# The last pair's expert chunks ahead of the last batch's values and sums, in an attention kernel with a mixture of experts behind it

## The chip, the cores and the metric

The kernel runs on one core of a Trainium2 chip. The metric is the device time of one execution in microseconds (us), the median of several. A core has a matrix engine (TensorE, PE in the rows; PEld is its weight load), a vector engine (VectorE, DVE), an engine for activation functions (ScalarE, ACT), GpSimd (POOL) and a sync engine (SyncE, SP), which here issues nearly all DMA transfers. Each engine runs its own list of instructions in order, and waits on semaphores where one needs what another has made. A wait therefore also holds up everything that stands behind it in that engine's list.

## The reference, cut to what matters

```python
x = x + attn(layernorm(x))        # x: (2, 2048, 256), 16 heads of 16
x = x + ffn(layernorm(x))
# attn, for each of the 32 (sequence, head) pairs:
cos   = l2norm(q) @ l2norm(k).T                       # 2048 x 2048
score = (1 + arccos(clip(cos))) ** -3.2
n_r, n_c = score.sum(-1), score.sum(-2)
probs = row_normalised(score / n_r / n_c);  out = probs @ v
# ffn: 16 routed experts (top 2 by softmax), 2 shared ones
s = softmax(u @ centroids.T + expert_biases);  g = top 2 of s
out = u + sum_e g[e] * (u @ Wr[e].T + br[e]) + (u @ (Ws[0] + Ws[1]).T + bs[0] + bs[1]) / 2
```

## The kernel before

The program has three blocks, one after the other, and each begins only when every engine has ended its list of the one before.

**Block 1** (lines 234 to 555) normalises the rows and makes the queries, keys and values.

**Block 2** (lines 689 to 1194) is the attention of all 32 heads and, beside it, side work. A head has two *batches* of 8 key tiles (BT = 8, 128 keys each against 2048 queries), so there are NB = 64 batches, n = 0 to 63. The loop runs in *periods* k of four batches m = 0 to 3, with n = 4k + m; the last period, LAST = 15, is written out without a loop. For each batch the matrix engine makes the cosines twice (`clip` and `mult`), the vector engine clips and multiplies them, and ScalarE runs the long chain of logarithm, sigmoid, arctangent, logarithm and exponential (`logs`, `halves`, `angles`, `scores`). X holds two batches; batch n uses the half X[:, n % 2]. When the exponentials of four key tiles are there, the vector engine's `values` (lines 951 and 953) divides the values v of these tiles by their column sums. It does so twice for each batch, four tiles at a time. The matrix engine's `add` (line 824) then multiplies the scores with these scaled values and accumulates in `ps_sum`, 8 calls of 8 recorded matmuls for a batch. After the second batch of a head the vector engine copies the sums out (`evac`, line 1085) and SyncE stores them to `head_out` (line 776). Block 2 can't end before this store of the last head has landed, nor before the last store of finished rows (line 749).

The side work, from period SIDE = 8 on, finishes the first sequence: each period takes one *pair* of row tiles (2 x 128 rows) through the output projection (m = 0), normalisation (m = 1), choice of experts (m = 2) and the experts. The expert weights lie in DRAM as NC = 9 *chunks* c = 0 to 8, each with two experts (512 KB; the last has one matrix, 256 KB). SyncE loads them into a ring of three buffers, `w_ring` (`side_chunk`, line 698): the load of chunk c waits until the vector engine has gathered chunk c - 3. For a chunk the matrix engine multiplies each of the two row tiles (h = 0, 1) by the chunk's weights (line 840, and 843 for the biases in the last one) into one of two PSUM banks, and the vector engine weights and adds the two experts onto the row tile, one operation for each (`side_gather`, line 1049, and 1045 for the last chunk). `CHUNKS = {2: (0, 4), 3: (4, NC)}` places chunks 0 to 3 at m = 2 and 4 to 8 at m = 3. In every batch, `emit` puts the side work behind the batch's own work.

Since no batch follows batch 63, SyncE also loads in batch 63 all nine chunks for block 3 into the half of X that batch 62 has left (line 767, the *preloads*), once the sums of batch 62 are made (line 765).

**Block 3** (lines 1271 to 1585) does the second sequence's projection and experts, 16 row tiles, with the preloaded weights. It starts with loads of the head sums (line 1282), a chain of small vector operations (lines 1458 to 1462), a store and a load of the row scales (lines 1303 and 1292), and then runs on the matrix engine.

The order in batch 63 before the change:

```
SyncE:   wait for the sums of batch 62; 9 preloads; wait for evac, store head_out; load chunks 7 and 8; store rows
TensorE: add(63, 0..7); chunks 4..8
VectorE: values(63) twice; evac; gather chunks 4..8
```

Of the kernel before, what the change touches and what calls it, by code (L numbers as in the profile page):

```python
# [5 lines left out]
def pre_ln_arccos_attention_moe_kernel(nc, x, w_qkv, b_qkv, w_out, b_out, centroids, expert_biases,  # L6
# [13 lines left out]
    P = 128  # L20
# [5 lines left out]
    NB = 2 * NH  # L26
# [14 lines left out]
    out_rows = out.rearrange("b s d -> (b s) d")  # L41
# [6 lines left out]
    NE = NR + 1  # L48
# [5 lines left out]
    with ctx:  # L54
# [630 lines left out]
        def has(k, m):  # L685

            return not (isinstance(k, int) and 4 * k + m >= NB)

        with nc.Block() as block:
            @block.sync  # L690
            def _(sp):
                def side_chunk(k, c):

                    if c >= 3 or not isinstance(k, int) or k > SIDE:

                        hold(sp, side_e_ok, (k - SIDE) * 2 * NE + (4 * (c - 2) if c >= 3 else (-6, -2, 0)[c]))
                    wide = D if c == NC - 1 else 2 * D
                    sp.dma_start(w_ring[c % 3][:, :, 0:wide], expert_w[c, :, :, 0:wide]).then_inc(side_w[c % 3], 16)

                def side_rows(k):  # L700

                    t2 = k - SIDE
                    if not isinstance(k, int) or k > SIDE:
                        hold(sp, side_u_ps, t2)
                        hold(sp, side_out, t2 * 16)
                    q = bass.ds((t2 % 2) * 2 * P, 2 * P)
                    for c in range(KC):
                        sp.dma_start(side_raw[:, c, :], head_out[c * 8:(c + 1) * 8, bass.ds(t2 // 2, 1), 0:HD, q].rearrange(
                            "h o r s -> (h o) r s")).then_inc(side_in, 16)
                        sp.dma_start(side_scale[:, c, :],  # L710
                                     row_scale[c * 8:(c + 1) * 8, bass.ds(t2 // 2, 1), q].broadcast_to(
                                         [8, HD, 2 * P])).then_inc(side_in, 16)
                    sp.dma_start(rows2[:, :, :], x_rows[bass.ds(t2 * 2 * P, 2 * P), :].rearrange(
                        "(j p) d -> p j d", p=P)).then_inc(side_in, 16)

                def side_before(k, m):
                    if m == 0 and isinstance(k, int) and k == SIDE:

                        sp.wait_ge(head_stored, H * 16)

                        sp.wait_ge(et_out, NE * 16)
                        for dst, r in ((side_den, HD), (side_nrow, HD + 1)):
                            sp.dma_start(dst, head_out[0:H, :, r, :].rearrange("h j s -> (h j) s")
                                         ).then_inc(side_sums, 16)
                        sp.wait_ge(side_scl_ok, 1)
                        sp.dma_start(row_scale[0:H, :, :].rearrange("h j s -> (h j) s"), side_scl
                                     ).then_inc(side_scl_out, 16)
                        sp.wait_ge(side_scl_out, 16)
                        for c in range(3):
                            side_chunk(k, c)  # L730
                    if m == 0:
                        side_rows(k)

                def side_chunks(k, m):
                    if m == 2:
                        for c in range(3, 7):
                            side_chunk(k, c)
                    if m == 3:
                        for c in range(7, NC):
                            side_chunk(k, c)  # L740

                def side_after(k, m):
                    side_chunks(k, m)
                    if m == 3:
                        if not (isinstance(k, int) and k == LAST):
                            for c in range(3):
                                side_chunk(k + 1, c)
                        hold(sp, side_e_ok, (k - SIDE + 1) * 2 * NE)
                        sp.dma_start(out_rows[bass.ds((k - SIDE) * 2 * P, 2 * P), :].rearrange(
                            "(j p) d -> p j d", p=P), rows2[:, :, :]).then_inc(side_out, 16)  # L750

                def emit(k, m, beside):
                    n = 4 * k + m
                    if beside == "tail":
                        side_before(k, m)
                    if beside == "weights":
                        if isinstance(k, int) and k == 0:
                            for e, dst in enumerate((e_nat[:, :, :], e_other)):
                                sp.dma_start(dst, Ws[e].rearrange("(c p) d -> p c d", p=P)).then_inc(en_in, 16)
                        else:  # L760
                            sp.dma_start(e_nat[:, :, :], Wr[bass.ds(4 * (k - 1) + m, 1), :, :].rearrange(
                                "o (c p) d -> p (o c) d", p=P)).then_inc(en_in, 16)
                    if isinstance(k, int) and n == NB - 1:

                        sp.wait_ge(sum_ps, (NB - 1) * BT)
                        for c in range(NC):
                            sp.dma_start(we_t[c], expert_w[c, :, :, 0:D if c == NC - 1 else 2 * D]).then_inc(t_in, 16)
                    if m % 2 == 0:
                        if has(k, m + 4):

                            hold(sp, cos_ok, mults(n + 1, BT - 1))
                            load_stacks(sp, k, m // 2 + 2)
                    else:
                        head = 2 * k + m // 2
                        hold(sp, sum_ok, head + 1)
                        sp.dma_start(head_out[bass.ds(head, 1)].rearrange("o j r s -> (o j r) s"),
                                     evac[:, :]).then_inc(head_stored, 16)
                    if beside == "weights":

                        hold(sp, et_ok, expert(k, m) + 1)  # L780
                        if isinstance(k, int) and k == 0:
                            dst = expert_w[NC - 1, :, :, 0:D]
                        else:
                            dst = expert_w[bass.ds(2 * (k - 1) + m // 2, 1), :, :, m % 2 * D:(m % 2 + 1) * D].rearrange(
                                "o p k n -> (o p) k n")
                        sp.dma_start(dst, e_t).then_inc(et_out, 16)
                    if beside == "tail":
                        side_after(k, m)

                periods(sp, emit)  # L790
                sp.wait_ge(head_stored, NH * 16)
                sp.wait_ge(side_out, KT // 2 * 16)

            @block.tensor
            def _(pe):
# [93 lines left out]
                    mm.then_inc(et_ps, 1)  # L889

                def emit(k, m, beside):
                    if m % 2 == 0 and has(k, m + 2):

                        pe.wait_ge(stack_in, (2 * k + m // 2 + 2) * LOADS)
                    if has(k, m + 1):
                        mult(k, m + 1, 0)
                    for i in range(BT):
                        add(k, m, i)
                    if has(k, m + 1):
                        for i in range(1, BT):  # L900
                            mult(k, m + 1, i)
                    if has(k, m + 2):
                        for i in range(BT):
                            clip(k, m + 2, i)
                    if beside == "weights":
                        weights(k, m)
                    if beside == "tail":
                        side_work(k, m)
                        side_chunks(k, *CHUNKS.get(m, (0, 0)))

# [9 lines left out]
            def _(dve):  # L920
# [151 lines left out]
                                            1.0 / NS if shared else 1.0, None, ALU.mult).then_inc(et_ok, 1)  # L1072

                def emit(k, m, beside):
                    for piece in range(len(EXP_PIECES)):
                        values(k, m, piece)
                    if has(k, m + 1):
# [13 lines left out]
                    if beside == "tail":  # L1091
                        if m == 0 and isinstance(k, int) and k == SIDE:
                            side_scales()
                            assert steps[0] == SCALE_STEPS
                        elif m == 0:
                            steps[0] = SCALE_STEPS + (k - SIDE) * PAIR_STEPS
                        side_work(k, m)
                        side_gather(k, *CHUNKS.get(m, (0, 0)))
                        if m == 3 and isinstance(k, int) and k == SIDE:
                            assert steps[0] == SCALE_STEPS + PAIR_STEPS  # L1100

# [509 lines left out]
```

## Time and profile before

| | |
|---|---|
| median of 3 runs | 5336.46 us (5336.09 to 5336.95) |
| the profiled execution's own time | 5337.28 us |
| its span, first to last instruction | 5335.6 us |
| ScalarE busy in the span | 4923.4 us, 92% |
| VectorE busy | 3274.6 us, 61% |
| TensorE matmuls busy | 3097.5 us, 58% |
| end of ScalarE's work in block 2 | 4995.0 us from the start |
| first instruction of block 3 | 5019.48 us from the start |

The profile is one execution on the chip. Its page gives the busy time of each engine, the DMA queues and the chain of work that ended last; the trace behind it gives each instruction with its start. Busy time is an average over stages that have different limits, so for a change in a stage of about 40 us one reads the instructions of this stage, in order of time.

### The profile page before, as it was taken

The page shows a single profiled execution, that of the slowest core. Times are in us where ns is not written, and L with a number is a line of the kernel's source. Part 1 is how long each engine was busy: PE and PEld are TensorE (multiplying, and loading weights), DVE is VectorE, ACT ScalarE, POOL GpSimd, SP SyncE. Part 2 cuts the span into 40 slices and gives each one's busy share as a digit, 9 for nine tenths or more (in the row PEclk, how much of TensorE's full clock was granted, in tenths as well). Part 3 has the DMA queues.
Part 4 walks back from the last instruction along what each step waited for, and adds up shares of the span by engine and source line. Part 5 has one row for each costly group of instructions (what it writes and reads, how often), then busy time and mean ns, then how long its engine had stood idle before and what let it go on. Part 6 is the DMA issues. An engine that isn't in the chain of part 4 may idle for free. (4 is left out here: it accounts for less than half of the span.)

```text
span 5335.6 us, 38170 instructions
## 1 busy us (share of the span) xinstructions
PE 3097.5 (58%) x10678; PEld 796.3 (15%) x10678; DVE 3274.6 (61%) x3861; ACT 4923.4 (92%) x2159; POOL 1808.4 (34%) x545
## 2 busy tenths in 40 slices
PE   7635565554444555444546657565655656565699
PEld 4200010000000000000001102111111111111244
DVE  7735665556545565545657676666767576666466
ACT  5799999999999999999989999999999999999521
POOL 0224433444334443334424443344333443334000
PEclk9866655667866656667566857686777668576799
DMA  2100000000000000000000101010010101010200
GB/s 87 63 8 14 18 14 14 14 18 18 14 18 16 12 10 10 6 6 10 12 29 24 36 10 52 2 51 10 30 32 24 36 10 51 7 47 2 82 28 16
DMA packets 71843, 128.14 MB, mean 24 GB/s; under 512 B 9654, under 2 KB 46937, under 8 KB 71706
## 3 DMA queue, kind: packets, MB, share of 16 engines
q1 hardware_dynamic: 70554, 122.50, 7.3%
q0 software_dynamic: 1152, 4.19, 0.3%
q14 instruction: 98, 0.80, 0.1%
q8 instruction: 39, 0.64, 0.0%
HBM read 96.77 MB, written 29.88 MB: 24 GB/s over the span
## 5 line engine op out<-in xcount | busy, mean ns | idle before, releaser
L1114 POOL TENSOR_TENSOR X<-X 128x2048 f32<-128x2048 f32 x504 | 1799.9, 3608 | 3001.3 <-DVE X L928 3001.3
L799 PE MATMUL psum<-stacks 128*128 128x512 bf16 x4096 | 1749.5, 524 | 1397.4 <-DVE X L942 1021.4
L942 DVE TENSOR_TENSOR X<-psum,X 128x1024 f32<-128x1024 f32 x1024 | 1194.3, 1218 | 1057.8 <-ACT X L1146 1046.5
L928 DVE TENSOR_SCALAR X<-psum 128x1024 f32<-128x1024 f32 x1024 | 1186.0, 1215 | 16.6 <-PE psum L799 13.9
L1168 ACT ACTIVATE X<-X 128x2048 f32<-128x2048 f32 x512 | 969.9, 1895 | 6.9
L1146 ACT ACTIVATE X<-X 128x4096 f32<-128x4096 f32 x256 | 904.8, 3604 | 0.7
L1138 ACT ACTIVATE X<-X,consts 128x8192 f32<-128x8192 f32 x128 | 903.7, 7107 | 0.0
L1154 ACT ACTIVATE X<-X 128x4096 f32<-128x4096 f32 (+1 forms) x192 | 897.8, 4739 | 2.7 <-DVE X L942 2.7
L1162 ACT ACTIVATE X<-X,consts 128x16384 f32<-128x16384 f32 x64 | 892.8, 13951 | 0.8
L824 PE MATMUL psum<-X,vp 128*32 128x512 f32 x4096 | 569.2, 715 | 474.1 <-DVE vp L953 473.8
L799 PEld LDWEIGHTS psum<-stacks 128*128 128x128 bf16 x4096 | 260.0, 105 | 2885.0 <-DVE X L942 1847.7
L951 DVE RECIPROCAL vp<-ncol 128x4 f32<-128x4 f32 x128 | 23.0, 180 | 580.2 <-ACT X L1168 542.2
L824 PEld LDWEIGHTS psum<-X,vp 128*32 128x32 f32 x4096 | 140.3, 129 | 885.8 <-issue 532.2
L840 PE MATMUL psum<-V,u_t 128*128 128x512 f32 (+1 forms) x576 | 255.7, 603 | 0.0
L1378 PE MATMUL psum<-X 128*128 128x512 f32 (+1 forms) x576 | 246.4, 578 | 0.0
L1049 DVE SCALAR_TENSOR_TENSOR rows<-psum,gate,rows 128x256 f32<-128x256 f32 x256 | 123.9, 484 | 115.2 <-PE psum L840 110.6
L1545 DVE SCALAR_TENSOR_TENSOR X<-psum,X 128x256 f32<-128x256 f32 x240 | 104.5, 479 | 75.9 <-PE psum L1378 70.9
L840 PEld LDWEIGHTS psum<-V,u_t 128*128 128x128 f32 x576 | 115.4, 203 | 136.5 <-issue 109.0
L1378 PEld LDWEIGHTS psum<-X 128*128 128x128 f32 x576 | 106.5, 191 | 112.5 <-issue 98.4
L953 DVE TENSOR_TENSOR vp<-V,vp 128x64 f32<-128x64 f32 x128 | 105.8, 826 | 19.4 <-DVE vp L951 18.6
L523 PE MATMUL psum<-X 128*128 128x512 f32 (+1 forms) x256 | 101.8, 521 | 0.7 <-ACT X L324 0.7
L1168 ACT ACTIVATION_READ_ACCUMULATOR X<-X 128x1 f32 x512 | 95.4, 186 | 0.0
(165 smaller groups left out, 1347.4 us busy)
## 6 DMA issues: line engine op xcount, KB each, us to landing
V<-expert_w SPq DMA_DIRECT2D x64, 512.0 KB, 3.6
stacks<-qk_parts SPq DMA_DIRECT2D x256, 64.0 KB
qk_parts<-X SPq DMA_DIRECT2D x96, 128.0 KB, 1.9
stacks<-qk_parts SPq DMA_DIRECT2D x64, 192.0 KB
head_out<-evac SPq DMA_DIRECT2D x32, 256.0 KB, 2.1
expert_w<-u_t SPq DMA_DIRECT2D x17, 256.0 KB, 2.6
X<-in_L_attn_x_dram POOLq DMA_DIRECT2D x8, 512.0 KB, 4.3
stacks<-qk_parts SPq DMA_DIRECT2D x32, 128.0 KB
```

The source lines that it names most:

```text
L799: return nc.tensor.matmul(dst, stacks[:, 1, buf, keys:keys + P], stacks[:, 0, buf, q0:q0 + n], start=True, stop=True)
L824: mm = nc.tensor.matmul(ps_sum[32 * j:32 * j + 32, :], vp[:, i, :], X[:, m % 2, i, j * 512:(j + 1) * 512], start=(m % 2 == 0 and i == 0), ...
L840: mm = nc.tensor.matmul(dst, u2_t[:, h, kc, :], w_ring[c % 3][:, kc, 0:wide], start=(kc == 0), stop=(kc == KC - 1 and wide == 2 * D))
L928: nc.vector.tensor_scalar(X[:, m % 2, i, j * CW:(j + 1) * CW], ps_cos[j % 2], -CLIP, CLIP, ALU.max, ALU.min).then_inc(cos_ok, 1)
L942: nc.vector.tensor_tensor(part, ps_cos[j % 2], part, ALU.mult).then_inc(cos_ok, 1)
L1114: nc.gpsimd.tensor_tensor(own, own, own, ALU.mult).then_inc(square_ok, 1)
L1138: nc.scalar.activation(own, own, ACT.Ln, bias=one_c, scale=-1.0).then_inc(log_ok, 1)
L1146: nc.scalar.activation(own, own, ACT.Sigmoid, scale=-0.5).then_inc(half_ok, 1)
L1154: nc.scalar.activation(own, own, ACT.Arctan).then_inc(atan_ok, 1)
L1162: nc.scalar.activation(own, own, ACT.Ln, bias=theta_c, scale=-2.0).then_inc(log2_ok, 1)
L1168: last = nc.scalar.activation(own, own, ACT.Exp, scale=POWER, accum_out=ncol[:, i:i + 1])
L1378: mm = nc.tensor.matmul(dst, u_t[j % 2][:, kc, :], we_t[c][:, kc, :], start=(kc == 0), stop=(kc == KC - 1 and wide == 2 * D))
```

## The change

In batch 63 alone (k = 15, m = 3, which the new helper `ends` picks out) the side work is placed ahead of the batch's own work on three engines. TensorE runs chunks 4 to 8 and then the sums `add(63, ...)`. VectorE gathers chunks 4 to 8 and then does the two `values` and the evacuation. SyncE loads chunks 7 and 8 first, then issues the nine preloads, then the store of the finished rows (which waits for the last gather), and then waits for the evacuation and stores `head_out`. The other 63 batches are as before; in `side_after` the test for the last period goes, since `ends` now excludes that case. No instruction of work is added or taken away.

```diff
+        def ends(k, m):
+            return isinstance(k, int) and 4 * k + m == NB - 1
...
# SyncE
+                def side_store(k):
+                    hold(sp, side_e_ok, (k - SIDE + 1) * 2 * NE)
+                    sp.dma_start(out_rows[...], rows2[:, :, :]).then_inc(side_out, 16)
...
-                    if isinstance(k, int) and n == NB - 1:
+                    if ends(k, m):
                         sp.wait_ge(sum_ps, (NB - 1) * BT)
+                        side_chunks(k, m)
                         for c in range(NC):
                             sp.dma_start(we_t[c], expert_w[...]).then_inc(t_in, 16)
+                        side_store(k)
...
-                    if beside == "tail":
+                    if beside == "tail" and not ends(k, m):
                         side_after(k, m)
...
# TensorE
                 def emit(k, m, beside):
+                    if ends(k, m):
+                        side_work(k, m)
+                        side_chunks(k, *CHUNKS.get(m, (0, 0)))
...
-                    if beside == "tail":
+                    if beside == "tail" and not ends(k, m):
                         side_work(k, m)
                         side_chunks(k, *CHUNKS.get(m, (0, 0)))
...
# VectorE
                 def emit(k, m, beside):
+                    if ends(k, m):
+                        side_gather(k, *CHUNKS.get(m, (0, 0)))
                     for piece in range(len(EXP_PIECES)):
                         values(k, m, piece)
...
-                        side_gather(k, *CHUNKS.get(m, (0, 0)))
+                        if not ends(k, m):
+                            side_gather(k, *CHUNKS.get(m, (0, 0)))
```

## Rows read from the trace of the kernel before

**Rows 1.** The page, its part on busy time: share of the span, instructions.

```profile
PE 3097.5 (58%) x10678; PEld 796.3 (15%) x10678; DVE 3274.6 (61%) x3861; ACT 4923.4 (92%) x2159; POOL 1808.4 (34%) x545
```

**Rows 2.** Windows over block 2's end: busy us (instructions), granted TensorE clock, DMA share, GB/s.

```profile
4960.00:4980.00 20.00, 15.69 (x34) 6.75 (x34) 10.23 (x28) 19.94 (x5) 0.00 (x0) 0.86 0.29 80
4980.00:4988.00 8.00, 0.00 (x0) 0.00 (x0) 0.41 (x2) 8.00 (x9) 0.00 (x0) 0.67 0.95 354
4988.00:5000.00 12.00, 10.55 (x66) 2.74 (x67) 1.09 (x3) 7.00 (x8) 0.00 (x0) 0.79 0.45 179
5000.00:5016.30 16.30, 16.27 (x43) 7.50 (x41) 8.16 (x17) 0.00 (x0) 0.00 (x0) 1.00 0.21 65
5016.30:5037.00 20.70, 0.01 (x1) 0.04 (x1) 5.66 (x8) 1.28 (x1) 0.13 (x2) 0.60 0.41 108
```

**Rows 3.** Timeline of the vector engine: start, us, operation, idle before it.

```profile
4978.27 1.00 DVE L1049 SCALAR_TENSOR_TENSOR rows<-psum,gate,rows 128x256 f32<-128x256 f32 x2 [0.71 <-PE psum L840]
4987.52 0.18 DVE L951 RECIPROCAL vp<-ncol 128x4 f32<-128x4 f32 x1 [8.24 <-ACT X L1168]
4987.74 0.23 DVE L953 TENSOR_TENSOR vp<-V,vp 128x64 f32<-128x64 f32 x1
...
4995.25 0.22 DVE L953 TENSOR_TENSOR vp<-V,vp 128x64 f32<-128x64 f32 x1
4999.24 0.69 DVE L1085 COPY evac<-psum 128x512 f32<-128x512 f32 x1 [3.76 <-PE psum L824]
5001.12 1.00 DVE L1049 SCALAR_TENSOR_TENSOR rows<-psum,gate,rows 128x256 f32<-128x256 f32 x2 [1.19 <-PE psum L840]
5002.91 1.00 DVE L1049 SCALAR_TENSOR_TENSOR rows<-psum,gate,rows 128x256 f32<-128x256 f32 x2 [0.78 <-PE psum L840]
...
5016.31 0.42 DVE L1045 TENSOR_TENSOR rows<-psum,rows 128x256 f32<-128x256 f32 x1 [1.19 <-PE psum L843]
```

**Rows 4.** Timeline of the matrix engine's matmuls, batch 62's end and batch 63.

```profile
4962.86 15.30 PE L840 MATMUL psum<-V,u_t 128*128 128x512 f32 x32
...
4995.53 3.64 PE L824 MATMUL psum<-X,vp 128*32 128x512 f32 x32 [1.43 <-DVE vp L953]
4999.10 14.86 PE L840 MATMUL psum<-V,u_t 128*128 128x512 f32 x36
```

**Rows 5.** Timeline of the matrix engine's weight loads, in the sums.

```profile
4996.41 0.13 PEld L824 LDWEIGHTS psum<-X,vp 128*32 128x32 f32 x4 [0.30 <-issue]
```

**Rows 6.** Timeline of SyncE: each line is a run of DMA issues.

```profile
4969.07 10.62 SPq L698 DMA_DIRECT2D V<-expert_w  x4
4979.75 4.55 SPq L767 DMA_DIRECT2D X<-expert_w  x9
5000.02 0.35 SPq L776 DMA_DIRECT2D head_out<-evac  x1
5004.00 4.01 SPq L698 DMA_DIRECT2D V<-expert_w  x2
5016.83 0.39 SPq L749 DMA_DIRECT2D out_dram<-rows  x1
```

**Rows 7.** DMA issues from 4960 to 5040: KB each, median us to landing.

```profile
X<-expert_w SPq DMA_DIRECT2D x8, 512.0 KB, 7.4
V<-expert_w SPq DMA_DIRECT2D x5, 512.0 KB, 3.6
...
X<-expert_w SPq DMA_DIRECT2D x1, 256.0 KB, 10.3
head_out<-evac SPq DMA_DIRECT2D x1, 256.0 KB, 2.0
V<-expert_w SPq DMA_DIRECT2D x1, 256.0 KB, 2.9
out_dram<-rows SPq DMA_DIRECT2D x1, 256.0 KB, 2.2
```

**Rows 8.** Timeline of ScalarE, the last record of batch 63.

```profile
4994.82 0.19 ACT L1168 ACTIVATION_READ_ACCUMULATOR X<-X 128x1 f32 x1
```

More of the change, by code:

```diff
@@ L740, in side_chunks @@
                             side_chunk(k, c)
+                def side_store(k):
+                    hold(sp, side_e_ok, (k - SIDE + 1) * 2 * NE)
+                    sp.dma_start(out_rows[bass.ds((k - SIDE) * 2 * P, 2 * P), :].rearrange(
+                        "(j p) d -> p j d", p=P), rows2[:, :, :]).then_inc(side_out, 16)
                 def side_after(k, m):
@@ L744, in side_after @@
                     if m == 3:
[L745 to L750, printed above, removed]
+                        for c in range(3):
+                            side_chunk(k + 1, c)
+                        side_store(k)
                 def emit(k, m, beside):
@@ L762, in emit @@
                                 "o (c p) d -> p (o c) d", p=P)).then_inc(en_in, 16)
-                    if isinstance(k, int) and n == NB - 1:
+                    if ends(k, m):
                         sp.wait_ge(sum_ps, (NB - 1) * BT)
+                        side_chunks(k, m)
                         for c in range(NC):
                             sp.dma_start(we_t[c], expert_w[c, :, :, 0:D if c == NC - 1 else 2 * D]).then_inc(t_in, 16)
+                        side_store(k)
                     if m % 2 == 0:
```

## The prediction

> **What bounds the kernel now.** I read the page first. ScalarE is busy for 92% of the span [rows 1], so as long as its chain runs, other work beside it costs nothing. The change lies in the last batch, where that chain ends, so the share says little here, and I went on to the end of ScalarE's list: its last record in block 2 begins at 4994.82 and ends at 4995.01 [rows 8]. Block 3 begins at 5019.48 (the table above). The 24.5 us between them are set by other engines, and everything in block 3 follows from its start. The question is what fills them, so the next views are the windows over this end and then the vector engine, the matrix engine and SyncE in order of time.
>
> The windows show a hole and then a crowd. From 4980 to 4988 the matrix engine does nothing at all and the vector engine 0.41 us [rows 2]; from 5000 to 5016.3 the matrix engine is busy for 16.27 of 16.30 us [rows 2]. The timelines say what each is. In the hole the vector engine has gathered chunk 3 (4978.27 + 1.00 = 4979.27) and then sits idle for 8.24 us until ScalarE's exponentials release the first `values` at 4987.52 [rows 3]. The crowd is chunks 4 to 8: matmuls from 4999.10 on, the last gather ending at 5016.31 + 0.42 = 5016.73 [rows 3, 4]. The store of the rows is issued at 5016.83, lands 2.2 us later at 5019.03 [rows 6, 7], and block 3 starts 0.45 us after that. So today's chain is: ScalarE's end, second `values`, half of the sums, chunks 4 to 8, store. Nothing in chunks 4 to 8 needs ScalarE's result. They only stand behind it in the lists of TensorE and VectorE.
>
> **The change, part by part.**
>
> *Chunks 4 to 8 move into the hole.* Their pace is set by the matrix engine. The gathers of chunk 3 and of the chunks in the crowd show the vector engine idle for 0.71 to 0.78 us before each pair of operations that takes 1.00 [rows 3]; together a steady 1.72 us from pair to pair. After 4978.27 the next gather (chunk 4, first row tile) therefore comes at 4979.99 and the second at 4981.71. From the second gather to the end of the last one took 5016.73 - 5002.91 = 13.82 us. Last gather ends: 4981.71 + 13.82 = 4995.53. (The first gather of the crowd came 1.79 us ahead of the second, since it began after other work; that is why I count from the second.) This takes full clock for granted: the granted clock is 1.00, which is 2.4 GHz, for chunks 4 to 8 today [rows 2], and after the change these chunks follow directly on chunks 0 to 3, whose 32 matmul records took 15.30 us [rows 4] against 8 x 1.72 = 13.76 at full speed. They began after a pause at the half clock, and the last of them run at the full one.
>
> *The weights for these chunks.* Chunks 3 to 6 are loaded in batch 62 as before; their four issues run from 4969.07 to 4979.69 [rows 6]. Chunk 7 waits for the gather of chunk 4, which ends at 4981.71 + 1.00 = 4982.71. It is issued at 4982.8 (SyncE follows a gather by 0.1 us in rows 3 and 6), lands 3.6 us later at 4986.4 [rows 7]. Its matmuls would begin six row tiles after those of chunk 4, at 4962.86 + 15.30 + 6 x 1.72 = 4988.5. Margin 2.1 us. Chunk 8 is issued after the gather of chunk 5, at 4982.8 + 3.43 = 4986.2, lands 2.9 us later at 4989.1 and is wanted at 4991.9: margin 2.8 us. Both waits on SyncE are new ahead of the preloads, and what is queued behind them is the next item.
>
> *The preloads start later.* They begin at 4979.75 today [rows 6] and would begin at 4986.6, behind chunk 8. Today's last one is issued about 4 us after the first and lands 10.3 us later [rows 7], some 14.3 us after the first issue. So they end at 5000.9 instead of 4994.0. Block 3 wants them at its first expert matmuls and starts at 5006.4 (below); cost 0, covered by 5.5 us and by block 3's own start-up, in which the matrix engine has 20.7 us without work [rows 2]. The rows' store is issued at 4995.6 behind them, lands with them or just after, and is out of the way by about 5003.
>
> *Values and sums move behind the gathers.* ScalarE has ended at 4995.01, half a us earlier, so neither `values` waits. ScalarE itself isn't held: what its batch 63 waits for is the `values` of batch 62. The first `values` takes from 4987.52 to 4987.97, 0.45 us [rows 3]: ready at 4995.98. The matrix engine starts 0.05 us after (4995.25 + 0.22 = 4995.47, then 4995.53 [rows 3, 4]), at 4996.03. The second `values` (another 0.45) is ready long before it is needed. The sums are 64 matmul records. Half of them took 3.64 us at full clock [rows 4]; sets of four are 0.13 + 0.30 = 0.43 us apart [rows 5], so 16 sets take 6.88 and the last drains in 0.2: 7.1 us, ending at 5003.1. Today the first half of these sums runs from 4988 on, partly at the half clock (mean 0.79 from 4988 to 5000 [rows 2]), and is hidden; now both halves are on the path, at full clock because the engine has been busy right up to them. If half the clock were granted to the first four sets, this term would be 1.7 us larger.
>
> *Evacuation and store.* Copy 0.07 us after the last matmul (4999.17 to 4999.24), 0.69 us long, store issued 0.09 us later [rows 3, 6]: 5003.95. It lands in 2.0 us [rows 7] and block 3 starts 0.45 later, at 5006.4. Against 5019.48 this is 13.1 us less. Another way to see it: the 17.5 us of the crowd leave the end, and half of the sums plus one `values` (3.6 + 0.5) and small change come onto it.
>
> *Block 3* keeps its own length. It starts with the same 20.7 us of idle matrix engine, so at the same half clock. The moment at which the clock rises can fall differently: after a pause it stood at the half level for about 3 us in chunks 0 to 3 (15.30 - 13.76 = 1.54 us lost, at half speed) and for about 5 us of the 12 in the sums (0.21 / 0.50 x 12 [rows 2]). The difference, 2 us at half speed, is 1 us gained or lost; with a little more for what two cases don't show, 1.2. I take 0.
>
> Sum against the profiled execution: span 5335.6 - 13.1 = 5322.5, own time 5337.28 - 13.1 = 5324.2. The median of the runs is 0.8 us below that execution's time, so I predict 5336.46 - 13.1 = 5323.4.
>
> *A rule that speaks against it.* After the change the matrix engine runs for 40 us through chunks in two PSUM banks that are handed back and forth with the vector engine; rows 2 show the clock at 1.00 for the 16.3 us of such work there is today. The Trainium skill ("TensorE: Matmul & The Clock Gate", section "A second HAM failure mode: psum-queue depth-cycling") tells of a kernel whose cycling through PSUM banks left small pauses and made the clock go back and forth between its two levels. By the rows the sum stays at 13.1; by that rule it would turn to the loss of the third rival. Another of its pages ("DMA: Bandwidth & Descriptors", section "Latency and other measured facts") gives an HBM access 0.2 us on average and 2 us at high load: chunk 8's load, with the preloads behind it, would then land 1.8 us later by estimate, which eats most of its 2.8 us but leaves the sum.
>
> **The rivals.**
>
> *First: chunk 8 is caught in the preload traffic.* Its 256 KB are issued 0.4 us ahead of 4.4 MB. If it lands as a middle preload does (7.4 us [rows 7]), it is there at 4993.6 instead of 4991.9, 1.7 us late: 5325.1. If it lands like the last one (10.3), it is 4.6 us late: gain 8.5, 5328.0. Against it: in the kernel before, chunk 6's load has the same neighbours (issued right ahead of the first preload), and none of the five 512 KB loads of the ring stands out from the median of 3.6 so far as to stop the steady gathers.
>
> *Second: the preload stream slows the chunk work itself.* Today it runs while only ScalarE and, later, the sums work; after the change it falls on the gathers and matmuls of chunks 6 to 8. The vector engine can slow by 70% before it sets the pace (0.71 idle beside 1.00 busy). If its operations doubled, each of about 5 pairs would take 2.0 in place of 1.72 plus the end of the last: 2 us, so 5325.4. If the final `head_out` store were caught by late preloads too, landing in 7.4 in place of 2.0 us, the gain would be 7.7: 5328.8. For it: the stream is heavy, 354 GB/s from 4980 to 4988 [rows 2]. Against it: ScalarE's 2048-wide exponentials keep their pace through it (7.00 us busy from 4988 to 4995, no gaps [rows 2]).
>
> *Third, on the other side: the clock falls.* If TensorE got the half clock all through chunks 4 to 8 and the sums, 17.2 + 7.1 = 24.3 us of its work would double: 24.3 - 13.1 = 11.2 us slower, 5347.7. It turns into a loss once more than 13.1 of those 24.3 us run at the half clock. For it only the rule above and the longer burst; against it the fourth line of rows 2.
>
> *Fourth: no effect,* because something else held the end of block 2. The candidates are SyncE's `head_out` store (issued at 5000.02, landed at 5002.0) and the preloads (landed at 4994), and both were done 17 us before block 3 started. I give it almost nothing.
>
> **How the numbers follow.** A change of 0.2% is 10.7 us, about what a measurement of this kernel tells from none, and the forecast of 13.1 is not far above it. Chances: forecast (gain 11.5 to 14.5) 0.80; first rival 0.06; second 0.07; clock falls 0.03; no effect, or a loss in these few waits of 5 us and more that I can't see, 0.04. The small ends of rivals one and two still gain over 10.7, so faster by over 0.2% 0.84, within 0.2% 0.13, slower 0.03. The forecast's own range is 5321.9 to 5325.0 (1.2 us for the clock's rise, 1.7 for cold sums). The range to hold 8 in 10 takes in the rivals' small ends: 5321.7 to 5326.5.
>
> **What would show it.** In the changed profile: the vector engine's gathers run on at 1.72 us from 4966 to about 4995.5 with no 8.2 us hole; both `values` at 4995.5 to 4996.4 without waiting for ScalarE; 64 sum matmuls in 7.1 us; the copy at 5003.2; the `head_out` store last, and block 3 at 5006.4. A gather gap before chunk 7 or 8 would be the first rival, gather pairs of over 1.0 us the second, a granted clock below 1.00 between 4966 and 5003 the third. The prediction is wrong if block 3 starts more than 2 us from 5006.4, or if block 3 itself is longer than 316 us by more than 1.5.

## The result

| | median, us | runs | ratio to before, 95% interval |
|---|---|---|---|
| before | 5336.46 | 12 | |
| changed | 5324.18 (5322.08 to 5327.56) | 12 | 0.9976 [0.9967, 0.9985] |

The change saves 12.3 us; 13.1 were forecast (5323.4), and the range was 5321.7 to 5326.5. The interval of the ratio reaches from 8 to 18 us saved, so the medians of this measurement can't tell 12.3 from 13.1. Three later measurements of the same kernel gave 13.2, 13.4 and 13.4 us.

The profiled execution is the slowest of its twelve (own time 5327.56, span 5325.9). It shows the forecast order at once. The line numbers are those of the changed kernel: 1060 is the gather (1049 before), 1056 the last chunk's (1045), 962 and 964 `values` (951 and 953), 1098 the evacuation (1085), 848 the chunk matmuls (840), 832 the sums (824). The vector engine, in order of time (start, us, operation, idle before it):

```profile
4963.70 0.19 DVE L1044 TENSOR_TENSOR gate<-small 128x32 f32<-128x32 f32 x1
...
4968.00 1.00 DVE L1060 SCALAR_TENSOR_TENSOR rows<-psum,gate,rows 128x256 f32<-128x256 f32 x2 [3.00 <-PE psum L848]
4970.60 1.00 DVE L1060 SCALAR_TENSOR_TENSOR rows<-psum,gate,rows 128x256 f32<-128x256 f32 x2 [1.60 <-PE psum L848]
4972.32 1.00 DVE L1060 SCALAR_TENSOR_TENSOR rows<-psum,gate,rows 128x256 f32<-128x256 f32 x2 [0.71 <-PE psum L848]
...
4980.90 1.00 DVE L1060 SCALAR_TENSOR_TENSOR rows<-psum,gate,rows 128x256 f32<-128x256 f32 x2 [0.71 <-PE psum L848]
4982.62 1.00 DVE L1060 SCALAR_TENSOR_TENSOR rows<-psum,gate,rows 128x256 f32<-128x256 f32 x2 [0.71 <-PE psum L848]
...
4994.64 1.00 DVE L1060 SCALAR_TENSOR_TENSOR rows<-psum,gate,rows 128x256 f32<-128x256 f32 x2 [0.71 <-PE psum L848]
...
4997.74 0.42 DVE L1056 TENSOR_TENSOR rows<-psum,rows 128x256 f32<-128x256 f32 x1 [1.19 <-PE psum L851]
4998.08 0.17 DVE L962 RECIPROCAL vp<-ncol 128x4 f32<-128x4 f32 x1
4998.29 0.23 DVE L964 TENSOR_TENSOR vp<-V,vp 128x64 f32<-128x64 f32 x1
...
5005.71 0.69 DVE L1098 COPY evac<-psum 128x512 f32<-128x512 f32 x1 [6.84 <-PE psum L832]
```

The idle 8.24 us of [rows 3] are gone. From chunk 3 (4980.90) the gathers run on into chunk 4 (4982.62), 1.72 apart, and on to the last. `values` follows at once, without waiting for ScalarE. One thing differs from the steady pace, at the front: the first two gathers are 2.60 apart, not 1.72 (1.78 in the kernel before). The matrix engine:

```profile
4964.34 31.05 PE L848 MATMUL psum<-V,u_t 128*128 128x512 f32 x68
...
4998.57 7.07 PE L832 MATMUL psum<-X,vp 128*32 128x512 f32 x64 [0.86 <-DVE vp L964]
```

The two runs of chunks in [rows 4] are one, and the sums are one run of 7.07 us. SyncE, and the landings of its transfers (KB each, median us to landing):

```profile
4971.71 17.74 SPq L702 DMA_DIRECT2D V<-expert_w  x6
4989.50 6.06 SPq L774 DMA_DIRECT2D X<-expert_w  x9
4998.26 0.40 SPq L748 DMA_DIRECT2D out_dram<-rows  x1
5006.49 0.34 SPq L784 DMA_DIRECT2D head_out<-evac  x1
5008.94 2.44 SPq L1296 DMA_DIRECT2D X<-head_out  x4
```

```profile
V<-expert_w SPq DMA_DIRECT2D x1, 256.0 KB, 2.9
X<-expert_w SPq DMA_DIRECT2D x1, 256.0 KB, 9.5
out_dram<-rows SPq DMA_DIRECT2D x1, 256.0 KB, 7.0
head_out<-evac SPq DMA_DIRECT2D x1, 256.0 KB, 2.0
```

The store of the rows took 7.0 us in place of 2.2 [rows 7], since it stands behind the preloads, and it cost nothing: it landed at 5005.3, before the copy of the sums had ended. `head_out` is now the last store, and block 3 starts 2.45 us after its issue.

**Reading 10.5 as 13.1.** Block 3 starts at 5008.94, only 10.5 us before the 5019.48 of the kernel before. Two executions aren't in step when they get here, so count from the gates, the vector engine's last operation before chunk 0. In the kernel before this is

```profile
4962.23 0.19 DVE L1033 TENSOR_TENSOR gate<-small 128x32 f32<-128x32 f32 x1
```

and from there to block 3 took 57.25 us. Here it takes 5008.94 - 4963.70 = 45.24, so 12.0 less. Of the 1.5 us by which the gates come later, 1.4 were there before any changed work: the vector engine began its multiplication for batch 63 at 4941.42, in the kernel before at 4940.04. They are drift in 4,940 us of attention. The missing 1.1 lie in the clock. Windows of one microsecond, two of the changed kernel and one of the kernel before (leaving out the counts in brackets, the seventh number behind the window is the granted clock):

```profile
4968.00:4969.00 1.00, 1.00 (x2) 0.42 (x2) 0.96 (x2) 1.00 (x1) 0.00 (x0) 0.50 0.00 0
4969.00:4970.00 1.00, 1.00 (x3) 0.30 (x2) 0.00 (x1) 1.00 (x1) 0.00 (x0) 0.76 0.00 0
```

```profile
4965.00:4966.00 1.00, 1.00 (x3) 0.33 (x2) 0.00 (x0) 0.99 (x2) 0.00 (x0) 0.66 0.03 8
```

In this execution the clock stays at its half level until past 4969, some 5 us after chunk 0 has begun (4964.34). In the kernel before it rose about 3 us after (4962.86 and 4965.7). The first gather came 3.41 us after the copy before it, not 3.08, and gathers 1 to 8 span 12.90 us, not 12.08: 1.15 us in all. In three later profiles of the changed kernel the clock rose as early as in the kernel before. There, gates to block 3 took 44.06, 44.06 and 44.10 us, 13.2 less than 57.25.

Block 3 is 0.8 us longer in the first profile as well: 317.0 us against 316.1. Its first vector operation behind the loads of the row scales comes 6.36 us after their issue (5020.56 to 5026.92), where it took 5.37 before (5031.04 to 5036.41); why isn't known. So the two spans differ by 12.0 - 1.5 - 0.8 = 9.7 us. The three later profiles had 315.9 to 316.2 us for block 3.

### The profile page after: what moved, and what is told of

Read it like the earlier page. It is cut to its first block and busy times, and to the rows that moved or that the text cites. A ratio compares the mean times of both kernels' runs of the same rounds, so it can differ in the third digit from the quotient of the medians.

```text
span 5325.9 us, 38037 instructions
## 1 busy us (share of the span) xinstructions
PE 3043.0 (57%) x10544; PEld 797.1 (15%) x10678; DVE 3275.9 (62%) x3861; ACT 4923.3 (92%) x2159; POOL 1808.9 (34%) x545
## 3 DMA queue, kind: packets, MB, share of 16 engines
HBM read 96.77 MB, written 29.88 MB: 24 GB/s over the span
## 5 line engine op out<-in xcount | busy, mean ns | idle before, releaser
L807 PE MATMUL psum<-stacks 128*128 128x512 bf16 x3962 | 1700.8, 522 | 1448.3 <-DVE X L953 1044.1
L939 DVE TENSOR_SCALAR X<-psum 128x1024 f32<-128x1024 f32 x1024 | 1186.1, 1216 | 17.7 <-PE psum L807 15.2
```

The costliest lines, as they stand in the source:

```text
L807: return nc.tensor.matmul(dst, stacks[:, 1, buf, keys:keys + P], stacks[:, 0, buf, q0:q0 + n], start=True, stop=True)
L939: nc.vector.tensor_scalar(X[:, m % 2, i, j * CW:(j + 1) * CW], ps_cos[j % 2], -CLIP, CLIP, ALU.max, ALU.min).then_inc(cos_ok, 1)
```

## The experiments

All times are medians of 7 to 11 runs, beside 21 to 28 runs of the kernel before on the same chip. The intervals of the ratios reach 5 to 6 us to each side (0.09 to 0.12%), so where 2 us matter the trace decides, counted from the gates. The runs came in three groups, each on one chip with the changed kernel beside it: "changed, again" stands beside the preloads ahead, two chunks ahead and chunks left out; the third beside the ten matmuls and the first of chunks 0 and 1 early; the fourth beside the 22 matmuls, the preloads last and the second of chunks 0 and 1 early.

| kernel | median, us | below the kernel before | ratio [95%] |
|---|---|---|---|
| changed, again | 5323.68 | 13.2 | 0.9975 [0.9966, 0.9985] |
| preloads ahead of chunks 7 and 8 | 5335.11 | 1.8 | 0.9997 [0.9988, 1.0006] |
| two chunks ahead | 5330.56 | 6.3 | 0.9989 [0.9980, 0.9998] |
| late chunks left out | 5320.17 | 16.7 | 0.9971 [0.9960, 0.9983] |
| ten more matmuls | 5324.60 | 12.6 | 0.9976 [0.9967, 0.9985] |
| 22 more matmuls | 5321.83 | 15.2 | 0.9972 [0.9961, 0.9982] |
| preloads last | 5334.80 | 2.2 | 0.9996 [0.9987, 1.0005] |
| chunks 0 and 1 early too | 5319.76; 5319.95 | 17.5; 17.1 | 0.9969 [0.9958, 0.9980]; 0.9971 [0.9959, 0.9982] |
| changed, third and fourth | 5323.81; 5323.63 | 13.4; 13.4 | 0.9975 [0.9966, 0.9985]; 0.9976 [0.9966, 0.9986] |

### The changed kernel again

> The changed kernel once more, beside the others on one chip. Theory: 12 to 13 us below the kernel before (block 3 starts about 13 us earlier than 5019.5, less up to 1.5 us when the matrix engine's clock rises late in chunk 0, which is now on the path). Rival: the gain of the first measurement was mostly scatter between executions; then anything from 9 to 15.

> The changed kernel beside the two above on the same chip: 12 to 13 us below the kernel before.

> The changed kernel beside the three above on the same chip: 12 to 13 us below the kernel before, block 3 from about 5006.4, or 1 us later when the clock rises late in chunk 0.

13.2, 13.4 and 13.4 us. Block 3 started at 5006.42, 5006.27 and 5004.96. The gain is not scatter.

### The preloads ahead of the loads of chunks 7 and 8

```diff
                         sp.wait_ge(sum_ps, (NB - 1) * BT)
-                        side_chunks(k, m)
                         for c in range(NC):
                             sp.dma_start(we_t[c], ...)
+                        side_chunks(k, m)
                         side_store(k)
```

> The changed order on TensorE and VectorE, but SyncE issues the nine preloads ahead of the loads of chunks 7 and 8. Theory (one queue, served in order): the preloads land until about 4994, chunk 7 behind them at about 4995.5 where its matmuls want it at 4988.5, so the matmuls stall some 7 us and the gain falls from 13 to about 6 us. Rival (loads that are issued later don't wait for the bytes ahead of them, chunk 7 lands in 3.6 us): no stall, gain 12 to 13 as in the changed kernel; then the new order on SyncE is without effect.

The stall is there and larger than expected. The vector engine, the matrix engine, and the DMA issue of chunk 7, made at 4986.51:

```profile
4990.68 1.00 DVE L1060 SCALAR_TENSOR_TENSOR rows<-psum,gate,rows 128x256 f32<-128x256 f32 x2 [0.71 <-PE psum L848]
5002.12 1.00 DVE L1060 SCALAR_TENSOR_TENSOR rows<-psum,gate,rows 128x256 f32<-128x256 f32 x2 [10.44 <-PE psum L848]
```

```profile
4998.23 6.76 PE L848 MATMUL psum<-V,u_t 128*128 128x512 f32 x12 [7.66 <-DMA V<-expert_w]
```

```profile
V<-expert_w SPq DMA_DIRECT2D x1, 512.0 KB, 11.7
X<-expert_w SPq DMA_DIRECT2D x1, 256.0 KB, 11.1
```

Chunk 7 took 11.7 us to land where the ring's loads take 3.6 [rows 7]: it waited for the 4.4 MB issued ahead of it. The matrix engine stood still for 7.66 us. The expectation had that. It left out that the clock falls during such a stall: the granted clock was 0.73 from 4994 to 4998 and 0.50 from 4998 to 5002. The gathers lie 11.44 apart in place of 1.72 (9.7 more) and the next pair 0.4 more, 10.1 us in all; 7.7 are the matrix engine's wait and the rest is its restart at half speed. Counted from the gates (4963.57), block 3 starts after 54.96 us, 10.9 later than in the changed kernel; the other 0.8 is the late rise of the clock in chunk 0, which this execution shows like the first profile (its first two gathers are 2.22 apart). The 0.5 left of the 11.4 us between the medians is less than scatter allows. So the new order on SyncE is a necessary part of the change. The Trainium skill ("DMA: Bandwidth & Descriptors", section "Queues, rings and completion order") says that each DMA engine takes the descriptors of a ring in order; this trace agrees, 11.7 us against 3.6.

### Only two chunks ahead

```diff
# TensorE and VectorE in batch 63
-   chunks 4..8, then values and sums
+   chunks 4, 5, then values and sums, then chunks 6..8
# SyncE: side_store(k) behind the store of head_out
```

> Only chunks 4 and 5 ahead of the values and sums of batch 63; chunks 6 to 8 stay behind them; the weights of 7 and 8 are loaded early. Theory (the tail behind ScalarE's end is a serial queue, and what fits into the 8.2 us hole is free): two chunks are 4 x 1.72 = 6.9 us, so 6.9 us below the kernel before. Rival (the gain comes from the start of the preloads and stores, not from the chunks): as in the changed kernel, 12 to 13.

6.3 us, near the 6.9 of the theory and far from 12 to 13: the gain is in proportion to the chunks that leave the tail. Yet in the trace, from ScalarE's end at 4994.28 to block 3 at 5013.59 it takes 19.3 us, and the kernel before took 24.5; only 5.2 less (the interval of the medians holds both). The difference is in the sums, matmuls first, then two windows with the granted clock:

```profile
4987.30 3.64 PE L833 MATMUL psum<-X,vp 128*32 128x512 f32 x32 [2.99 <-DVE vp L967]
4994.82 5.34 PE L833 MATMUL psum<-X,vp 128*32 128x512 f32 x32 [3.88 <-DVE vp L967]
```

```profile
4995.00:4997.00 2.00, 2.00 (x16) 0.56 (x12) 0.00 (x0) 0.00 (x0) 0.00 (x0) 0.67 1.02 418
4997.00:4999.00 2.00, 2.00 (x12) 0.43 (x8) 0.00 (x0) 0.00 (x0) 0.00 (x0) 0.50 1.01 406
```

With the hole half filled, the first half of the sums gets the full clock, where it is hidden, and the second half gets the half clock after a wait of 3.88 us, where it is on the path: 5.34 in place of 3.64, 1.7 us lost. That the same stretch had 406 to 418 GB/s of preloads isn't the cause: the first half ran beside 345 GB/s of them, at a granted 1.00, and took 3.64 us, and in the changed kernel all 64 sums took 7.07 us with the preloads still landing.

### Chunks 4 to 8 left out

Every engine leaves out chunks 4 to 8 of the last pair, so the outputs of this pair lack these experts; the order of all else is that of the kernel before. One time moves with it: with the loads of chunks 4 to 6 gone, the preloads start at 4967.25 in place of 4979.75. They were not on the path before either (landed at 4994.0, block 3 at 5019.48).

> The kernel before with chunks 4 to 8 of the last pair left out on all engines (the outputs of that pair lack these experts and the shared one). Theory: nothing but this work stands between the evacuation and block 3, so block 3 starts at 4999.93 + 0.09 + 2.0 + 0.45 = 5002.5, 17 us below the kernel before; this is the floor that ScalarE's end sets for any order. Rival (something else, such as the preloads, also holds block 3, for instance its first expert matmuls or its loads): less than 15.

16.7 us. SyncE issues the two stores and block 3's first load:

```profile
4997.95 0.35 SPq L779 DMA_DIRECT2D head_out<-evac  x1
4998.42 0.39 SPq L752 DMA_DIRECT2D out_dram<-rows  x1
5001.27 1.79 SPq L1285 DMA_DIRECT2D X<-head_out  x3
```

ScalarE ended at 4992.93 in this execution, so block 3 follows 8.3 us after it, where it took 24.5 before. What is left is second `values`, half of the sums, copy and stores. It isn't quite the floor: the store of the rows is issued behind that of `head_out`, lands 2.4 us later, at 5000.8, and holds block 3 for some 0.8 us; with that store out of the way it takes 7.45 us (last experiment). The changed kernel's median is 3.5 us above this one's.

### More matmuls ahead of chunk 0

In batch 62, before the wait for the gates, with n = 10 and then n = 22:

```diff
+                    if isinstance(k, int) and k == LAST and m == 2:
+                        pe.wait_ge(side_e_ok, (k - SIDE) * 2 * NE)
+                        for _ in range(n):
+                            nc.tensor.matmul(ps_side[0][:, 0:512], identb[:, :], stacks[:, 0, 1, 0:512], ...)
```

> The changed kernel, and in batch 62, in the pause before the last pair's gates come, the matrix engine runs ten more matmuls of 128 x 512 in bf16 whose result is never read. Theory: the half clock at the start of chunk 0 is now on the path, and with the engine kept busy it is gone: 1.5 to 2.7 us below the changed kernel. Rival (that loss is still hidden somewhere): the same as the changed kernel within 0.5 us.

Nothing was gained (12.6 us against 13.4), but the experiment had missed its aim. The windows:

```profile
4957.00:4960.00 3.00, 2.56 (x12) 0.98 (x10) 2.83 (x8) 3.00 (x2) 0.00 (x0) 1.00 0.00 0
4960.00:4962.40 2.40, 0.00 (x0) 0.00 (x0) 2.06 (x11) 2.40 (x2) 0.00 (x0) 0.97 0.00 0
4962.40:4965.00 2.60, 2.51 (x5) 1.33 (x6) 0.45 (x2) 2.58 (x2) 0.00 (x0) 0.50 0.00 0
```

The ten ran at full clock, 2.32 us in all, and ended at 4959.5. The clock then stayed up through the idle stretch and fell just as chunk 0 began. So 22, to fill the pause:

> As the kernel with ten more matmuls, with 22 of them, so that the matrix engine is busy until just before the last pair's gates come (ten ended at 4959.5, 3 us early, and the clock fell at 4962.4 as chunk 0 began). Theory (the half clock at the start of chunk 0 is on the path): chunks 0 to 8 take 1.4 us less than 29.9 + 2.2, the first two gathers lie 1.72 apart, the first gather comes some 1.3 us sooner after the gates, and block 3 starts 1.3 to 1.6 us earlier than in the changed kernel. Rival (the fall of the clock doesn't hang on this pause): no difference, as with ten.

```profile
4957.95 4.91 PE L921 MATMUL psum<-stacks,identb 128*128 128x512 bf16 x22
4963.20 0.39 PE L883 MATMUL psum<-ident,gate 128*18 128x128 f32 x2 [0.34 <-DVE gate L1049]
4963.43 28.50 PE L848 MATMUL psum<-V,u_t 128*128 128x512 f32 x68
```

The 68 records from chunk 0 into chunk 8 take 28.50 us where three profiles of the changed kernel show 29.88 to 29.91. From the gates (4962.96) to block 3 (5005.47) it takes 42.5 us against 44.1: 1.55 us less, as expected, and the medians differ by 1.8. The half clock at chunk 0, hidden in the kernel before by the hole behind chunk 3, is on the path after the change. (That it was hidden before is read from the 8.24 us of idle behind chunk 3; the kernel before with these matmuls was not run.)

### The preloads last

```diff
                         side_chunks(k, m)
-                        for c in range(NC): sp.dma_start(we_t[c], ...)
                         side_store(k)
...
                         sp.dma_start(head_out[...], evac[:, :]).then_inc(head_stored, 16)
+                        if ends(k, m):
+                            for c in range(NC): sp.dma_start(we_t[c], ...)
```

> The changed kernel with the nine preloads issued after the store of head_out. Theory of a queue that is served in order: the chunk work is as in the changed kernel, the preloads start at about 5004.3 and land at about 5018.5; SyncE reaches block 3 at about 5009, and block 3's first loads, issued behind them, land at about 5019 in place of 5013, so the time is 7 to 9 us above the changed kernel, some 5 below the kernel before. Rival (where the preloads stand costs nothing as long as block 3's experts start after 5024): the same as the changed kernel, or below it if the preload stream slowed the chunks.

11.2 us above the changed kernel, the theory's way and more. SyncE's issues, block 3's first vector operation, and the landing of block 3's small loads:

```profile
5001.71 4.56 SPq L786 DMA_DIRECT2D X<-expert_w  x9
5006.91 2.44 SPq L1297 DMA_DIRECT2D X<-head_out  x4
```

```profile
5017.27 1.75 DVE L1473 RECIPROCAL X<-X 128x256 f32<-128x256 f32 x1 [16.05 <-DMA X<-head_out]
```

```profile
X<-head_out SPq DMA_DIRECT2D x4, 64.0 KB, 8.5
```

From the issue to the first operation it took 10.4 us against 4.1 in the changed kernel (5006.42 to 5010.56), and block 3 itself 5329.7 - 5006.91 = 322.8 us against 316.2. Block 3 also starts 3.2 us later, counted from the gates: SyncE first issues the nine preloads (4.56 us), so block 3 comes 5.60 us behind the store of `head_out` in place of 2.45. These two make 9.8. The profiled execution is one of the fast ones of its eleven (5331.34, median 5334.80), so of the rest of 11.2 no more can be said than that it may be scatter. The chunk work was no faster without the preload stream beside it (29.90 us for the same 68 records).

### Chunks 0 and 1 in the earlier pause too

```diff
# batch 62, VectorE: behind its two values, ahead of mult(63)
+   choose the experts, gather chunks 0 and 1
# batch 62, TensorE: behind add(62), ahead of mult(63, 1..7)
+   transpose the gates, chunks 0 and 1
```

> The changed kernel, and in batch 62 the choice of experts and chunks 0 and 1 come ahead of the multiplication of batch 63, into the pause of the vector engine from 4921.5 to 4940. Theory: the remaining seven chunks end at about 4984.5, before the first values (4987.5), so ScalarE's end sets the rest, as in the kernel with the late chunks left out: 17 us below the kernel before, 4 to 5 below the changed kernel. Rival: chunk 1's gather ends after 4940.9, the multiplication of batch 63 starts late and ScalarE with it; each us there costs one at the end, so the gain falls to that of the changed kernel or below.

> The kernel with chunks 0 and 1 ahead of the multiplication of batch 63, measured again beside the changed kernel: 17 us below the kernel before, 4 below the changed kernel, block 3 from 5002.2.

The version is 17.5 and 17.1 us below the kernel before and 4.1 and 3.7 below the changed kernel. The intervals of the two ratios overlap, but both measurements and both traces say the same. The vector engine of the first:

```profile
4936.95 1.00 DVE L1069 SCALAR_TENSOR_TENSOR rows<-psum,gate,rows 128x256 f32<-128x256 f32 x2 [0.71 <-PE psum L852]
4939.81 18.96 DVE L962 TENSOR_TENSOR X<-psum,X 128x1024 f32<-128x1024 f32 x16 [1.86 <-ACT X L1175]
...
4981.13 0.42 DVE L1065 TENSOR_TENSOR rows<-psum,rows 128x256 f32<-128x256 f32 x1 [1.19 <-PE psum L855]
4987.19 0.18 DVE L971 RECIPROCAL vp<-ncol 128x4 f32<-128x4 f32 x1 [5.63 <-ACT X L1197]
```

The gather of chunk 1 ends at 4937.95 and the multiplication still waits 1.86 us for ScalarE, so the chain isn't touched. All chunks are done at 4981.55, and the first `values` waits for ScalarE again. Block 3 starts at 5002.18, 7.45 us after ScalarE's end: nothing is left on the path but what needs its result. The second profile shows the same 7.46 us.

## Why the prediction was right

**The chain of before.** Confirmed by leaving the late chunks out (16.7 us) and by moving two of them (6.3 us). They stood behind ScalarE's result without needing it.

**Its own signs.** The prediction called itself wrong if block 3 started more than 2 us from 5006.4. In the first profile it started at 5008.94, 2.5 us off. The sign was set in the time of one execution, without room for drift: the later gates (1.5 us) and the clock's late rise (1.15) account for all of it. In the other three it started at 5006.42, 5006.27 and 5004.96. The sign of the third rival (a granted clock below 1.00 between 4966 and 5003) also showed in the first profile, until past 4969, but as the late end of the half level at the start of chunk 0 and not as a fall.

**Pace and place of chunks 4 to 8.** Forecast: last gather ends 4995.53 with gates as in the kernel before. In the three profiles whose clock rose as early as there, it ends at 4995.65, 4995.50 and (gates 1.4 us early) 4994.18. Counted from the gates this is 33.3 us in all three, as forecast. The 64 sums took 7.07 us against 7.1. Block 3 follows at 5006.27 where the gates come as in the kernel before, against 5006.4. No error had to cancel another for the 13.1 to hold.

**Weights.** Chunk 8 landed in 2.9 us with the preloads right behind it, so the first rival didn't show. Nor did the higher HBM latency at high load that the prediction takes from the Trainium skill ("DMA: Bandwidth & Descriptors", section "Latency and other measured facts"), in this load, which ran ahead of the stream and not within it. The second rival didn't show either: beside the stream the gathers of chunks 6 to 8 kept 1.00 us each, 1.72 apart, and the last store landed in 2.0 us. The order mattered more than I expected before that run (about 7 us): the other way round costs 11.4.

**Preloads later, at cost 0.** Right, with less cover than forecast: in the third profile the last one was issued at 4991.9 and landed 10.7 us later, at 5002.6 and not at 5000.9, so 3.7 us before block 3 instead of 5.5. I had named two covers, this stretch ahead of block 3 and block 3's own pause in matmuls. The run with the preloads last had only the second, and lost 11.2 us: what matters is that the queue is empty when block 3's first loads are issued.

**Evacuation, store, block 3.** `head_out` landed in 2.0 us and block 3 followed as forecast. Block 3 took 315.9 to 316.2 us in three profiles and 317.0 in the first, against 316.1 before.

**The clock.** I allowed up to 1.2 us for the moment at which the clock rises, but only in block 3. It was the start of chunk 0 that moved the first profile by 1.15 us. I had counted from chunk 3's gather at 4978.27, which carries that execution's loss in it. After the change that loss is on the path and differs between executions. The third rival didn't come: the granted clock was 1.00 from 4980 to 5000 in the changed kernel, so what the prediction cites from the Trainium skill ("TensorE: Matmul & The Clock Gate", section "A second HAM failure mode: psum-queue depth-cycling") wasn't seen here.

## What to carry to other kernels

Where an engine's list ends in a wait, look at what stands behind it and doesn't need the result: it can fill the hole for nothing, up to the hole's length, and the saving is counted in the work that leaves the tail. Here there were two such waits of the vector engine, 8.24 us before the first `values` and 7.08 before the second; half of the sums, which the matrix engine did in the second, came onto the path in exchange. When a hole is filled, the losses that it hid come onto the path with it, here the half clock at the start of a burst; count the new chain from its own beginning, here the gates. On one DMA queue, small urgent loads go ahead of a bulk load, and the bulk load goes ahead early enough that the queue is empty when the next stage asks.

## What the runs showed of the hardware that I had not expected

A 512 KB load behind 4.4 MB on the same queue took 11.7 us to land, and 64 KB loads 8.5 us, where the same loads with nothing ahead of them took 3.6 and 2.3; a 256 KB load right ahead of the 4.4 MB took 2.9, as if alone.

The clock of the matrix engine can fall after the idle stretch has ended. With ten more matmuls it was 0.97 through 2.4 us without work and 0.50 from the moment chunk 0 began; with two chunks moved it was 1.00 through the 3.88 us of wait before the second half of the sums and fell some 0.9 us after that half had begun. Filling part of a pause can therefore shift the slow stretch onto work that matters: with two chunks moved, the first half of the sums took 3.64 us and the second 5.34, where the kernel before had its slow stretch in the first, hidden half and took 3.64 us for the second.
